# MoE stage: gate times up product first, combine weights second, with the gates four chunks ahead and the down products six behind

### Which function is being tuned?

```python
def _L0_ffn_ref(x, gate_w, W1, W2, W3, Ws1, Ws2, Ws3):     # x: 256 tokens x 256; E=16, I=176, shared hidden 352
    weights, indices = _gate(xt, gate_w)   # sigmoid, best 2 of 4 groups, top 4 of 16, normalised
    combine = jnp.einsum('tk,tke->te', weights, jax.nn.one_hot(indices, E, dtype=weights.dtype))
    h1 = jnp.einsum('td,eid->tei', xt, W1)
    h3 = jnp.einsum('td,eid->tei', xt, W3)
    g = jax.nn.silu(h1) * h3 * combine[:, :, None]
    y = jnp.einsum('tei,edi->td', g, W2)
    z = jax.nn.silu(xt @ Ws1.T) * (xt @ Ws3.T) @ Ws2.T
    return (y + z).reshape(shape)

    x = x + 0.5 * _L0_ffn_ref(_layernorm(x), ...)     # stage 1
    x = x + _L0_attn_ref(_layernorm(x), ...)
    x = x + 0.5 * _L0_ffn_ref(_layernorm(x), ...)     # stage 3
    x = x + 0.5 * _L1_ffn_ref(_layernorm(x), ...)
    x = x + _L1_attn_ref(_layernorm(x), ...)
    x = x + 0.5 * _L1_ffn_ref(_layernorm(x), ...)
```

### Which lines change?

The product of silu and h3 is now taken first, for routed chunks into one of eight buffers u that lie on the memory of QKT (used by the attention stages only), and the multiplication by the combine weights is a second operation, `combined`, which alone waits for them. The gates (`gated`) of chunks 3 to 6 go into the routing and behind it; from then on VectorE does combined(n), gated_low(n - 1), gated(n + 4). On TensorE the transposes of the combine weights move from behind up product 5 to behind up product 8, and the down product of a chunk follows the up product six chunks later, not four. ScalarE's order of silu, high part and weight split follows.

```diff
--- before.py
+++ after.py
@@ -43,7 +43,9 @@
 WARM_COPY = 1
 WARM_ROPE = 3, 2, 4, 4
 WARM_MARK = 2, 4, 6
-LAG = 4
+AHEAD = 4
+COMB_AT = 8
+LAG = COMB_AT - SC + 1
 SLOTS = 4
 G_SLOTS = 5
 
@@ -111,7 +113,7 @@
 
 
 LN_SEMS = "xn tp xtf x_new "
-MOE_SEMS = LN_SEMS + "xhi xlo logits score comb combT up silu scaled h_free ghi glo down y"
+MOE_SEMS = LN_SEMS + "xhi xlo logits score comb combT up silu h_free g ghi glo down y"
 CORE_SEMS = "v_one v_hi v_lo q_hi q_lo k_hi k_lo qkT qkT_act qkT_dve S nmax P PT PT_hi PT_lo PV yn yT yTs proj "
 ROPE_SEMS = LN_SEMS + CORE_SEMS + "qk v rot k_lo_first"
 MARK_SEMS = LN_SEMS + CORE_SEMS + "wq kv kvf q own x_own sq sqm mean roots spread rows near mask"
@@ -149,7 +151,7 @@
         rsmall = sb("rsmall", 6 * NT * E)
         run = slots("run", 3, NT * (8 + E))
         comb = sb("comb", NT * P)
-        silu_s, scaled_s, g_s = (slots(n, SLOTS, SEQ) for n in ("silu", "scaled", "g"))
+        silu_s, g_s = (slots(n, SLOTS, SEQ) for n in ("silu", "g"))
         ghi_s, glo_s = (slots(n, G_SLOTS, SEQ, BF16) for n in ("ghi", "glo"))
 
         AQ = sb("AQ", NT * H * 4 * HD, BF16)[:, :]
@@ -161,6 +163,7 @@
         rot, rot_t = ([scratch[:, (k + s) * 2 * D:(k + s + 1) * 2 * D] for s in range(NT)] for k in (4, 4 + NT))
         PT_hi, PT_lo = ([scratch_b[:, (k + s) * 4 * P:(k + s + 1) * 4 * P] for s in range(4)] for k in (16, 20))
         QKT = sb("QKT", GROUPS * 4 * SEQ, BF16)
+        u_s = [QKT[:, :].bitcast(F32)[:, s * SEQ:(s + 1) * SEQ] for s in range(2 * SLOTS)]
         nmax, rsum = sb("nmax", 2 * GH), sb("rsum", 2 * 2 * GH)
         Y, YT = sb("Y", 4 * P)[:, :], sb("YT", 4 * P)[:, :]
 
@@ -310,16 +313,18 @@
                                         ALU.subtract).then_inc(S["xlo"], 1)
             split_low()
 
-            def gated(n, between=lambda: None):
-
-                s, a = n % SLOTS, silu_s[n % SLOTS]
+            def gated(n):
+
                 dve.wait_ge(S["silu"], n + 1)
-                if n >= SC:
-                    a = scaled_s[s]
-                    nc.vector.tensor_tensor(a, silu_s[s], psC, ALU.mult).then_inc(S["scaled"], 1)
-                    between()
-                    dve.wait_ge(S["scaled"], n - SC + 1)
-                nc.vector.tensor_tensor(g_s[s], a, h3(n), ALU.mult).then_inc(S["h_free"], 1)
+                if n < SC:
+                    nc.vector.tensor_tensor(g_s[n % SLOTS], silu_s[n % SLOTS], h3(n), ALU.mult).then_inc(S["h_free"], 1)
+                else:
+                    nc.vector.tensor_tensor(u_s[n % (2 * SLOTS)], silu_s[n % SLOTS], h3(n), ALU.mult).then_inc(S["h_free"], 1)
+
+            def combined(n):
+
+                dve.wait_ge(S["h_free"], n + 1)
+                nc.vector.tensor_tensor(g_s[n % SLOTS], u_s[n % (2 * SLOTS)], psC, ALU.mult).then_inc(S["g"], 1)
 
             def gated_low(n):
                 s = n % G_SLOTS
@@ -331,7 +336,11 @@
             routing(dve, S, gated, gated_low)
             dve.wait_ge(S["combT"], 1)
             for n in range(SC, CH):
-                gated(n, lambda: n > SC and gated_low(n - 1))
+                combined(n)
+                if n > SC:
+                    gated_low(n - 1)
+                if n + AHEAD < CH:
+                    gated(n + AHEAD)
             gated_low(CH - 1)
             for q in range(NT):
                 dve.wait_ge(S["y"], q + 1)
@@ -379,8 +388,8 @@
             for k in range(4):
                 src, dst = ties[k % 2], ties[(k + 1) % 2]
                 link(nc.vector.tensor_tensor(dst[:, :, 8:], src[:, :, 8:], src[:, :, 8 - 2 ** k:8 + E - 2 ** k], ALU.add))
-                if k == 1:
-                    gated(1)
+                if k % 2:
+                    gated(1 + k // 2)
             link(nc.vector.tensor_scalar(left, left, -1.0, float(TOPK), ALU.mult, ALU.add))
             for t in range(NT):
                 link.free(nc.vector.scalar_tensor_tensor(tile(wts, t, E), ties[0][:, t, 8:], left[:, t:t + 1],
@@ -389,14 +398,17 @@
             gated_low(1)
             link(nc.vector.tensor_tensor(wts, wts, above, ALU.add))
             link(nc.vector.tensor_tensor(wts, wts, score[:, :], ALU.mult))
+            gated(3)
             link(nc.vector.tensor_reduce(wsum, te(wts), axis=AX, op=ALU.add))
             link(nc.vector.reciprocal(wsum, wsum))
+            gated(4)
             shape = [P, NT, E, P // E]
             c4 = comb[:, :].rearrange("p (t e r) -> p t e r", t=NT, r=P // E)
             nc.vector.tensor_tensor(c4, te(wts).unsqueeze(3).broadcast_to(shape),
                                     wsum.unsqueeze(2).unsqueeze(3).broadcast_to(shape), ALU.mult).then_inc(S["comb"], 1)
-            gated(2)
             gated_low(2)
+            for n in range(5, SC + AHEAD):
+                gated(n)
 
         def moe_scalar(act, S, split):
 
@@ -419,18 +431,30 @@
                 nc.scalar.activation(silu_s[n % SLOTS], h1(n), ACT.Silu).then_inc(S["silu"], 1)
 
             def high(n):
-                act.wait_ge(S["h_free"], n + 1)
+                if n < SC:
+                    act.wait_ge(S["h_free"], n + 1)
+                else:
+                    act.wait_ge(S["g"], n - SC + 1)
                 if n >= G_SLOTS:
                     act.wait_ge(S["down"], n - G_SLOTS + 1)
                 nc.scalar.activation(ghi_s[n % G_SLOTS], g_s[n % SLOTS], ACT.Copy).then_inc(S["ghi"], 1)
 
+            def split_for(n):
+                split(range(EARLY + 1 + n + (n > 0), EARLY + 3 + n))
+
             silu(0)
-            for n in range(CH):
-                if n + 1 < CH:
-                    silu(n + 1)
+            for n in range(SC):
+                silu(n + 1)
                 high(n)
-
-                split(range(EARLY + 1 + n + (n > 0), EARLY + 3 + n))
+                split_for(n)
+            for n in range(SC + 1, SC + AHEAD):
+                silu(n)
+                split_for(n - 1)
+            for n in range(SC, CH):
+                if n + AHEAD < CH:
+                    silu(n + AHEAD)
+                high(n)
+                split_for(n + AHEAD - 1)
 
         def moe_tensor(pe, S):
 
@@ -491,7 +515,7 @@
             for c in range(CH):
                 if c:
                     up(c)
-                if c == SLOTS + 1:
+                if c == COMB_AT:
                     pe.wait_ge(S["comb"], 1)
                     for q in range(NT):
                         mm = nc.tensor.transpose(tile(psC, q, P), tile(comb, q, P), ident)
```

### What did one profiled run look like?

How to read it: one execution, slowest core, us unless ns; L and a number is a source line. 1 busy time by engine, 2 the same in 40 slices (tenths; PEclk the granted TensorE clock), 3 DMA queues, 4 the chain that set the end, 5 groups by cost and what they waited for, 6 DMA issues and landing times.

```text
span 212.8 us, 4195 instructions; the slowest of 8 cores (209.2 to 212.8 us)
## 1 busy us (share of the span) xinstructions
PE 190.5 (90%) x1605; PEld 144.4 (68%) x1612; DVE 149.3 (70%) x403; ACT 115.0 (54%) x254; POOL 49.1 (23%) x39
## 2 busy tenths in 40 slices
PE   7299489999999998898899999999999989798764
PEld 2178368888888454577647988888887657356542
DVE  2579989987665657999465886565566569878562
ACT  2575267876733517899355354233335334769540
POOL 0375759998830003200000000000000001520000
PEclk9757969999999999999799999999999999999988
DMA  5999937899200000000000000000000000000000
GB/s 98 297 289 334 291 98 211 216 202 328 118 0 3 0 2 0 0 3 3 0 0 5 0 3 0 0 5 0 3 0 0 3 0 0 2 3 0 5 0 25
DMA packets 4772, 13.55 MB, mean 64 GB/s; under 512 B 656, under 2 KB 1296, under 8 KB 4624
## 3 DMA queue, kind: packets, MB, share of 16 engines
q1 hardware_dynamic: 4752, 13.27, 21.3%
HBM read 13.14 MB, written 0.13 MB: 62 GB/s over the span
## 4 chain that ended last, share of the span: by engine, by line
PE 64%; DVE 22%; ACT 6%; DMA 3%; issue 3%; SPq 1%; ACTq 0%; DVEq 0%
PE pp L449 28%; PE pp L483 15%; PE pp L264 6%; DMA scratch<-in_wall 3%; DVE scratch L607 3%; DVE nmax L601 3%; PE pp L1183 2%; PE pp L762 2%; ACT scratch L650 2%; ACT scratch L641 2%; PE pp L880 2%; DVE run L381 1%; PE pp L273 1%; PE pp L707 1%; PE pp L444 1%
## 5 line engine op out<-in xcount | busy, mean ns | idle before, releaser
L449 PE MATMUL pp<-xT_hi,w_hi 128*128 128x256 bf16 x200 | 55.8, 283 | 3.0 <-ACT xT_hi L410 2.7
L449 PE MATMUL pp<-xT_hi,w_lo 128*128 128x256 bf16 x200 | 55.7, 282 | 0.0
L449 PE MATMUL pp<-xT_lo,w_hi 128*128 128x256 bf16 x200 | 55.3, 282 | 0.0
L1230 POOL TENSOR_TENSOR w_lo<-scratch,w_hi 128x768 bf16<-128x768 f32 x24 | 40.6, 1696 | 19.2 <-ACT w_hi L1240 18.4
L419 ACT ACTIVATE silu<-pp 128x256 f32<-128x256 f32 x50 | 18.8, 378 | 31.5 <-PE pp L449 31.5
L319 DVE TENSOR_TENSOR scaled<-silu,pp 128x256 f32<-128x256 f32 x44 | 18.4, 418 | 21.4 <-ACT silu L419 21.4
L329 DVE TENSOR_TENSOR glo<-g,ghi 128x256 bf16<-128x256 f32 x50 | 28.7, 573 | 3.9 <-ACT ghi L425 3.1
L425 ACT ACTIVATE ghi<-g 128x256 bf16<-128x256 f32 x50 | 20.6, 412 | 17.1 <-DVE g L322 16.8
L483 PE MATMUL pp<-w_hi,ghi 128*128 128x256 bf16 x100 | 27.5, 275 | 0.0
L483 PE MATMUL pp<-w_hi,glo 128*128 128x256 bf16 x100 | 27.4, 274 | 0.0
L483 PE MATMUL pp<-w_lo,ghi 128*128 128x256 bf16 x100 | 27.4, 274 | 0.0
(11 more groups left out here) (182 smaller groups left out, 309.0 us busy)
## 6 DMA issues: line engine op xcount, KB each, us to landing
scratch<-in_wall SPq DMA_DIRECT2D x25, 384.0 KB, 7.7
wm<-in_wmisc SPq DMA_DIRECT2D x1, 2312.0 KB, 12.6
cf<-in_const_f SPq DMA_DIRECT2D x1, 353.0 KB, 6.6
x<-in_x SPq DMA_DIRECT2D x2, 128.0 KB, 2.6
cb<-in_const_bf SPq DMA_DIRECT2D x1, 224.0 KB, 6.6
out<-x_own SPq DMA_DIRECT2D x1, 128.0 KB, 1.7
cf<-in_const_f SPq DMA_DIRECT2D x1, 72.5 KB, 3.4
gate<-in_gate SPq DMA_DIRECT2D x1, 16.0 KB, 5.3
```

The source lines that it names most:

```text
L449: return nc.tensor.matmul((h1(c), h3(c))[m], w[:, at], xs[:, k * SEQ:(k + 1) * SEQ], start=first, stop=last, skip_group_check=(c == 0))
L1230: nc.gpsimd.tensor_tensor(w_lo[:, at], w_stage[c % STAGES], w_hi[:, at], ALU.subtract).then_inc(w_lo_done, 1)
```

### How fast was the old version?

| | |
|---|---|
| time, median of 3 (lowest to highest) | 215.4 us (214.04 to 216.72) |
| span of the profiled execution, slowest core | 212.8 us (cores 209.2 to 212.8) |
| busy: PE, DVE, ACT, POOL | 190.5, 149.3, 115.0, 49.1 us |
| PE, longest single wait: transposes of comb L497, for DVE comb L396 | 3.4 us |
| chain that ended last, by engine | PE 64%, DVE 22%, ACT 6% |
| DVE L319, L322 (128x256 fp32, one operand in PSUM) | 418 and 412 ns |
| DVE L329 (glo, all in SBUF) | 573 ns mean |
| POOL L1230 (w_lo, stage 1 only) | 24 times, 1696 ns |

### What did the forecast say?

TensorE was taken to bound both MoE stages. Idle time of +2.4 us and +2.0 us at the stage ends made +4.4, weighed with the other side to +3.6: 219.0 us, range 214.6 to 221.8.

### Did it help?

Run time went up by 2.0%.

With the change the kernel took 219.5 us (219.22 to 220.49) against 215.4 us: ratio 1.0197, 95% interval 1.0149 to 1.0245: slower, clear of noise, by about 2%. In some executions of a kernel two to four cores ran at a lower clock and the time was 8 to 9% longer; every ratio here is taken from executions without that. The profiled execution spans 217.4 us on its slowest core (core 7; the others 216.0 to 216.9), against 212.8 us. Lines of the changed kernel have other numbers: the routing steps L354 to L396 are now L363 to L407, up products L473, down products L507, w_lo on GpSimd L1254, and the product of silu and h3 of a routed chunk, L322, writes a tile that the trace calls QKT.

The account below looks back on a forecast made before the run.

Parts of the forecast that it names:

- The trigger, an earlier gate 2: First MoE stage: gate 2 near 24.2 us lets ScalarE split chunks 8 to 11; GpSimd busy 25.4 to 32 us.
- three held steps: VectorE routing, first MoE stage: each waits for one GpSimd operation of 1.6 us, so gate 3 comes near 31 us.
- TensorE's idle time in the stage: First MoE stage: 6.3 us against 3.9, +2.4, including a 4.8 us wait and 1.5 us ahead of chunks 5 and 6.
- The evidence for the hold: VectorE routing: a step issued while GpSimd worked took 1.52 us, one with GpSimd idle 0.18 us.
- The clock: TensorE, first MoE stage: falls behind the 4.8 us wait as before, where it cost about 1.7 us; nothing added.
- The ends of the stages: Both MoE stages: six down products (3.9 us) wait for VectorE's remaining 4.2 us; about +1.0 us each, +2.0 in all.
- the case that GpSimd does no harm: First MoE stage: gates 3 and 4 by 27.8 us, clock holds, 3.1 us won, tails take 2.0 back: 214.3 us.

### Why was the prediction right?

- **Main cause.** The change made the kernel slower by 2.0% (219.5 us against 215.4) because in the first MoE stage it moved GpSimd's w_lo operations beside the end of the routing. Four VectorE steps with two SBUF operands, 0.2 to 0.4 us of work each, then waited for one GpSimd operation of 1.65 us apiece, and the gate of chunk 3, which up product 7 needs, stood behind them. TensorE waited 6.2 us for it. With the weight splits (ScalarE's rounding and with it GpSimd's low part) held back until that gate, and the rest of the change kept, the steps took 0.18 to 0.43 us, the wait was 0.6 us, and the kernel took 213.15 us: 6.4 us less. With GpSimd as busy as ever but gates 3 and 4 moved ahead of the held steps, it took 215.98 us.
- **The trigger, an earlier gate 2, was right.** It was foreseen that gate 2 would come near 24.2 us and let ScalarE split weight chunks 8 to 11 at once, with GpSimd busy from 25.4 to 32 us. The trace has gate 2 ending at 24.0 us and GpSimd busy from 25.31 to 31.92. Moving gate 2 alone in the kernel before made it 1.15% slower.
- **How many steps are held: one too few.** The prediction counted three held steps (the low part of gate 1 and the two products on the weights) and had gate 3 near 31 us, so a wait of 4.8 us. The comparison with the count of ties, a scalar_tensor_tensor with two SBUF inputs, was held as well (1.80 us for two where 0.38 is the work). Gate 3 ended at 32.4 us and the wait was 6.2 us: 1.4 us missed. With the shorter waits ahead of chunks 5 and 6 (1.1 us, not 1.5), TensorE's idle time in the stage rose from 3.6 to 7.3 us on the slowest cores: +3.7, where +2.4 was forecast.
- **The evidence for the hold was thinner than it looked.** It set a step that took 1.52 us beside GpSimd against another step that took 0.18 us with GpSimd idle. The first has a single SBUF operand, the second two. The conclusion stood: the same steps were then seen both held and free.
- **The clock: right on most cores, too small on the slowest.** It was foreseen to fall as in the kernel before, where it cost 1.7 us, so nothing was added for it. Behind the 6.2 us wait five cores lost 1.5 to 1.7 us, two lost 2.3 and 2.5, and the slowest, which started up product 7 already at the lower clock and left it only near the end of up product 8, lost 3.1. With the wait filled by products that nobody reads, the same matmuls ran at the full clock on all cores, and the kernel took 218.04 us: 1.5 us less.
- **The ends of the stages: too large.** The prediction took six down products behind the last up product and a stall of 1.0 us in each MoE stage. There are seven, since down product 18 also follows it, so TensorE has 0.66 us more of work to do while VectorE catches up; the stall measured 0.5 us in each stage.
- **The sum.** The forecast had +2.4 us of idle time and +2.0 us at the ends, 4.4 us, weighed to 3.6 us with the case that GpSimd does no harm. Measured are 4.1 us. In the terms of the sum the runs show +3.7 us of idle time and +1.0 us at the ends: two misses that cancel. So the size is close partly by luck, while the path to it (gate 2, GpSimd, held steps, gate 3, TensorE) was right. On the slowest core alone stage 1 ends 5.35 us later, as its clock cost 1.4 us more than before. Part of that comes back by chance: the slowest core of the kernel before had the lower clock for a while at 102 to 108 us (0.72), that of the changed kernel had not, and its attention stage is 1.4 us shorter for it (36.65 us, as on the six cores of the kernel before without such a stretch).
- **Had GpSimd done no harm.** For this case the prediction named 214.3 us, with stops of some 2 us and 2.0 us lost at the ends. With the splits held back the kernel took 213.15 us. The stops were longer, 2.8 to 3.7 us, and the ends cost 1.0 us and not 2.0; the clock held, as foreseen.

### What carries over to other kernels?

When a change lets a producer run earlier, follow the chain to the engine at its end: here one gate, freed 3.7 us earlier, started GpSimd at the worst moment. Where VectorE has a chain of small dependent steps with both inputs in SBUF, as here, count one whole GpSimd operation for each step that falls into GpSimd's busy time. Then either hold GpSimd back for the length of the chain, or keep what other engines wait for (here the gates, one operand in PSUM, not held in any of these traces) ahead of the chain. An engine that waits long can pay twice, in the wait and in the clock behind it; what it pays for the clock differs from core to core, so read it on all of them and not on the slowest alone.

### What did the runs show of the hardware?

- GpSimd did not slow down while VectorE's small steps queued beside it: four operations in 6.61 us, 1.65 us each, as alone. VectorE got one step in at each boundary and then waited a whole operation again, so steps of 0.18 to 0.43 us of work took 1.56 to 1.81 us four times in a row.
- The hold seems to go the other way too, though no run tests it. VectorE's own w_lo operation, with two SBUF operands, started at 11.79 us and took 0.95 us; the GpSimd operation that started at 11.97 took 2.27 us, where one alone takes 1.64.
- The low clock came while TensorE still waited. In the kernel before, after a wait of 3.4 us, the slowest core went on for 0.8 us at the full clock. After the 6.2 us wait the matmuls followed at 0.17 us and then 0.21 us from start to start, against 0.11 at the full clock, from the first on and on every core. The lower clock lasted 6 us on the slowest core and some 3 us on five others. Of the eight cores before, two had no lower clock at all between 28 and 32 us.
